# Latent attention with two accumulator sets in turn, and the next pair's projections in the idle set's PSUM banks

## The edit

Chunk n (counted through all pairs) accumulates in banks 4 and 5 if n is even and in 6 and 7 if it is odd. A projection goes into one of the two banks that the chunk then being accumulated does not use. The first product of a chunk no longer waits for the copy of the chunk before it, but for whatever last had its own two banks: the copy of two chunks ago, or a projection. A projection in turn waits for the copy of the chunk that had its bank. `pair_sides` places the two halves of each projection in consecutive units, on a grid of 63 places in the 144 units of a pair. The first place of a chunk is its unit 4 (of a pair's first chunk, which has only units 0 to 3, this is the next chunk's unit 0), and the last place in chunks 0 to 6 has its halves beside the first two units of the next chunk. The work that is computed is the same.

```diff
--- before.py
+++ after.py
@@ -56,6 +56,8 @@
 def pair_sides(NC, p):
 
 
+
+
     if p + 1 >= NP:
         return {}
     todo = []
@@ -63,11 +65,16 @@
         todo += [("K", c, 0), ("Q", c, 0), ("Q", c, 1)]
         if p % 2:
             todo += [("V", c, 0), ("V", c, 1)]
-    units = sum(4 * c + 4 for c in range(NC)) - 8
+    spots = []
+    for c in range(NC):
+        first = 2 * c * (c + 1)
+        last = first + 4 * c + 4 + (1 if c < NC - 1 else -1)
+        spots += range(first + 4, last, 2)
     sides = {}
     for i, unit in enumerate(todo):
+        spot = spots[i * len(spots) // len(todo)]
         for half in range(2):
-            sides.setdefault(4 + (2 * i + half) * units // (2 * len(todo)), []).append(unit + (half,))
+            sides.setdefault(spot + half, []).append(unit + (half,))
     return sides
 
 
@@ -397,6 +404,12 @@
         G = len(A2U)
         GP = G // NP
         LAG = 3
+
+        def side_bank(g, side):
+
+            p, c, u, nk = A2U[g - LAG]
+            return 6 - (p * NC + c) % 2 * 2 + side % 2
+
 
         ENDS = {g: i for i, g in enumerate(g for g, x in enumerate(A2U) if x[2] == x[3] - 1)}
 
@@ -662,6 +675,7 @@
 
             for b in range(8):
                 take(b)
+            drained.clear()
             e.wait_ge(sem["ones_set"], 2)
             side = 0
             for g in range(G + LAG):
@@ -685,7 +699,7 @@
                                        QB[s][h][:, c * 512 + o:c * 512 + 512], start=True, stop=True)
                     ins.then_inc(sem["sc_ps"], 1)
                     for kind, cc, i, half in SIDES[p].get(g % GP, []):
-                        b = 6 + side % 2
+                        b = side_bank(g, side)
                         side += half
                         if half == 0:
                             take(b)
@@ -713,12 +727,13 @@
                             e.wait_ge(sem["v0_sb"], 2 * (c + 1))
                         else:
                             e.wait_ge(sem["v_sb"], 2 * ((p // 2 - 1) * NC + c + 1))
-                        if n:
-                            e.wait_ge(sem["acc_sb"], n)
+                        for h in range(2):
+                            take(4 + n % 2 * 2 + h)
+                            drained[4 + n % 2 * 2 + h] = ("acc_sb", n + 1)
                     o = max(0, u - 4 * c) * 128
                     vo = u * 384 + (p % 2) * 192
                     for h in range(2):
-                        ins = e.matmul(bank(4 + h, o, 512), VB[p // 2 % 2][:, vo + h * 64:vo + h * 64 + 128],
+                        ins = e.matmul(bank(4 + n % 2 * 2 + h, o, 512), VB[p // 2 % 2][:, vo + h * 64:vo + h * 64 + 128],
                                        pt[(g - LAG) % 6][:, h * 512 + o:h * 512 + 512],
                                        start=(u == 0), stop=(u == nk - 1))
                     ins.then_inc(sem["pv_ps"], 1)
@@ -1221,7 +1236,7 @@
                     e.wait_ge(sem["pv_ps"], g - LAG + 3)
                     if n >= 2:
                         e.wait_ge(sem["atn_sb"], 2 * (n - 1))
-                    e.tensor_copy(out=accs[n % 2][:], in_=psum[:, 2048:3072]).then_inc(sem["acc_sb"], 1)
+                    e.tensor_copy(out=accs[n % 2][:], in_=psum[:, 2048 + n % 2 * 1024:3072 + n % 2 * 1024]).then_inc(sem["acc_sb"], 1)
 
 
             def tile_moments(L):
```

## The computation

```python
x = x + latent_attention(layernorm(x))      # (8, 4096, 1024); 16 heads, causal  <- the change is here
x = x + ffn(layernorm(x))                   # low-rank: U1, V1, gelu, U2, V2
x = x + window_attention(layernorm(x))      # 16 heads, window of 256
x = x + ffn(layernorm(x))

def latent_attention(x):
    c_q, c_kv = x @ W_DQ, x @ W_DKV                     # latents of width 256
    Q = concat(c_q @ W_UQ, rope(c_q @ W_QR))            # 64 + 32 per head
    K = concat(c_kv @ W_UK, rope(x @ W_KR) for all heads)
    V = c_kv @ W_UV                                     # 64 per head
    scores = clip(Q @ K.T, -80.0, 80.0)
    weights = softmax(where(causal, scores, -inf) / sqrt(96))
    return (weights @ V) @ W_O
```

## Baseline

| | |
|---|---|
| median of three runs | 3084.7 us |
| the profiled execution | 3071.88 us |
| its span on the slowest core | 3070.3 us (all cores 3053.4 to 3070.3 us) |
| TensorE matmuls busy | 2764.5 us, 90% |
| ScalarE busy | 2027.5 us, 66% |
| VectorE busy | 1770.5 us, 58% |
| GpSimd busy | 745.8 us, 24% |
| mean granted TensorE clock | 0.976 |
| units of the latent attention, first to last exponential | 168.0 to 1403.7 us |
| in a stretch of 200 us of them (1000 to 1200 us) | ScalarE 186.64, TensorE 177.63, VectorE 134.18, GpSimd 24.32 us busy; clock 0.99 |

### Profiler output for the unedited kernel

The page is one execution under the profiler, slowest core; times in us unless marked ns, Lnnn a source line. Parts: engine busy times, 40 slices in busy tenths (PEclk is TensorE's granted clock), DMA queues, the critical chain, the costliest instruction groups (busy, mean ns, idle before and its releaser), DMA issues.

```text
span 3070.3 us, 52347 instructions; the slowest of 8 cores (3053.4 to 3070.3 us)
## 1 busy us (share of the span) xinstructions
PE 2764.5 (90%) x14752; PEld 1219.7 (40%) x14752; DVE 1770.5 (58%) x3648; ACT 2027.5 (66%) x2564; POOL 745.8 (24%) x1039
## 2 busy tenths in 40 slices
PE   4879898889898988887999998999999997699999
PEld 2433343334333433333444443444444443244444
DVE  4756676666666666654545454666666655353543
ACT  2579999999999999994454453455555553345445
POOL 2311111111111111212313121233333323263431
PEclk9999999999999999998999999999999997799999
DMA  8300000000000000531432250111111103213221
GB/s 200 110 23 6 10 6 10 6 10 6 8 6 10 6 10 6 89 104 45 84 116 102 106 148 25 37 34 32 41 32 34 32 13 78 74 47 114 107 103 76
DMA packets 73423, 161.77 MB, mean 53 GB/s; under 512 B 8640, under 2 KB 42304, under 8 KB 73024
## 3 DMA queue, kind: packets, MB, share of 16 engines
q1 hardware_dynamic: 67392, 138.50, 13.5%
q0 software_dynamic: 5760, 19.93, 4.1%
HBM read 126.02 MB, written 50.33 MB: 57 GB/s over the span
## 4 chain that ended last, share of the span: by engine, by line
PE 73%; ACT 11%; DVE 7%; issue 5%; DMA 2%; POOL 1%; ACTq 0%; SPq 0%; DVEq 0%; POOLq 0%
PE psum L684 11%; PE psum L721 10%; ACT pt L990 9%; PE psum L740 8%; PE psum L775 7%; PE psum L765 7%; PE psum L852 4%; PE psum L833 3%; PE psum L842 2%; PE psum L917 2%; PE psum L878 2%; PE psum L874 2%; PE psum L583 2%; PE psum L754 2%; PE psum L787 2%
## 5 line engine op out<-in xcount | busy, mean ns | idle before, releaser
L990 ACT ACTIVATE pt<-psum 128x1024 bf16<-128x1024 f32 (+3 forms) x1152 | 1041.4, 949 | 74.5 <-PE psum L684 62.4
L684 PE MATMUL psum<-QB,KB 128*128 128x512 bf16 (+3 forms) x2304 | 649.0, 363 | 88.3 <-ACT pt L990 77.3
L721 PE MATMUL psum<-pt,VB 128*128 128x512 bf16 (+3 forms) x2304 | 647.5, 363 | 63.1 <-DVE accs L1224 45.9
L1209 DVE TENSOR_SCALAR pt<-pt 128x1024 bf16<-128x1024 bf16 x896 | 421.6, 482 | 356.4 <-ACT pt L990 354.2
L1026 ACT ACTIVATE hid<-psum,b_s 128x512 bf16<-128x512 f32 x512 | 349.4, 688 | 352.2 <-PE psum L765 347.2
L1449 POOL TENSOR_TENSOR atn<-accs,lnd 64x512 bf16<-64x512 f32 x128 | 165.6, 1293 | 1071.8 <-ACT lnd L1003 1048.0
L1334 DVE TENSOR_REDUCE mx<-psum 128x1 f32<-128x384 f32 (+2 forms) x512 | 254.9, 539 | 230.3 <-PE psum L878 211.8
L684 PEld LDWEIGHTS psum<-QB,KB 128*128 128x128 bf16 x2304 | 183.4, 97 | 424.5 <-issue 348.8
L721 PEld LDWEIGHTS psum<-pt,VB 128*128 128x128 bf16 x2304 | 216.7, 98 | 311.2 <-issue 111.9
L1107 ACT ACTIVATE pc<-psum 128x1024 bf16<-128x1024 f32 (+2 forms) x192 | 190.2, 991 | 213.7 <-PE psum L900 213.7
L765 PE MATMUL psum<-pl,W_v 128*128 128x512 bf16 x1024 | 305.7, 381 | 4.9 <-DVE atc L1349 3.9
(11 more groups left out here) (120 smaller groups left out, 3554.9 us busy)
## 6 DMA issues: line engine op xcount, KB each, us to landing
xa<-x SPq DMA_DIRECT2D x32, 512.0 KB, 5.6
att<-aD SPq DMA_DIRECT2D x16, 1024.0 KB, 8.0
xr<-x SPq DMA_DIRECT2D x32, 512.0 KB, 8.6
x2D<-xr SPq DMA_DIRECT2D x32, 512.0 KB, 2.6
xc<-x2D SPq DMA_DIRECT2D x32, 512.0 KB, 3.8
xr<-x2D SPq DMA_DIRECT2D x32, 512.0 KB, 7.8
out<-xr SPq DMA_DIRECT2D x32, 512.0 KB, 2.7
aD<-atn SPq DMA_DIRECT2D x64, 128.0 KB, 1.9
```

What stands on the lines that cost most here:

```text
L684: ins = e.matmul(bank((g % 2) * 2 + h, o, 512), KB[s][h][:, u * 128:u * 128 + 128], QB[s][h][:, c * 512 + o:c * 512 + 512], start=True, st ...
L721: ins = e.matmul(bank(4 + h, o, 512), VB[p // 2 % 2][:, vo + h * 64:vo + h * 64 + 128], pt[(g - LAG) % 6][:, h * 512 + o:h * 512 + 512], s ...
L990: e.activation(out=pt[g % 6][:].rearrange("p (h j) -> p h j", h=2)[:, :, o:512], in_=psum[:, (g % 2) * 1024:(g % 2) * 1024 + 1024] .rearra ...
L1209: e.tensor_scalar(out=pg, in0=pg, scalar1=P_HI, scalar2=P_LO, op0=ALU.min, op1=ALU.max).then_inc(sem["pt_rdy"], 1)
```

## Forecast, written ahead of the run

The prediction took ScalarE to bound the stage the change acts on. It set 8 us gained at the copy against 2 us lost to late projections: 6 us off about 3078, thus 3072 us, range 3042 to 3100.

## Measured

The kernel now needs 0.63% more time.

The change made the kernel slower by 0.63%: the ratio of the time after to the time before is 1.0063, with a 95% interval of 1.0037 to 1.0088. Over six runs the kernel after had a median of 3103.65 us (3094.17 to 3486.16). The ratio is formed from undisturbed executions alone (in the others the cores of one half of the chip, or of both, ran at a lower granted clock), so it is not the ratio of the medians of all runs (in the series of six the one before was 3139.1 us). The profiled execution of the kernel after took 3094.17 us, its cores 3074.9 to 3092.6 us.

The account below looks back on a forecast made before the run.

Parts of the forecast that it names:

- What bounds the stage: Latent attention: ScalarE sets the pace, its exponentials, waits and reciprocals making 1237 us, the whole stage; TensorE has slack, waiting 77.3 us.
- The wait for the copy is covered: Each chunk's first product: 45.9 us of waiting for the copy removed, little on the path, 8 us gained.
- The projections in the last place: At 20 of 64 chunk ends: next first product waits some 0.7 us more, 14 us on TensorE, 2 us on the path.
- the 1.9 us of reciprocals: At chunk ends: ScalarE's three reciprocal instructions take 1.9 us, in which TensorE catches up.
- The sum: Whole kernel: 6 us gained from about 3078 us, thus about 3072 us, no change.
- the strongest rival: Latent attention: ScalarE's 62.4 us of waiting are late echoes of copy waits; all 45.9 us come back, about 3030 us.

## Looking back

### Why the prediction was wrong

The main cause of the measured outcome is a fall of TensorE's granted clock. At 14 of the 64 chunk ends the first product of the next chunk now waits about 2.1 us for a key projection to be moved out of its bank, and at 12 of these (core 2) TensorE's granted clock then falls from 2.4 to 1.2 GHz, mostly for 3.4 us. With seven matmuls put into each of these waits, and nothing else changed, the product started as late after the copy as ever, the clock stayed up, and the stage of the latent attention fell from 1255.8 to 1242.6 us: 13.2 of the 20.0 us that the change had added to its 1235.8 us. The other 6.8 us come with the new places of the projections; put into the kernel before by themselves, these cost 7.1 us.

**What bounds the stage: right in the main, but the slack is not everywhere.** The prediction said that ScalarE sets the pace there and that TensorE has slack. The exponentials with their idle time and reciprocals do fill the stage. But ScalarE does an exponential every 0.957 us in the last pair, which has no projections, and a unit that holds half a projection takes TensorE 1.08 us. In such units TensorE sets the pace, before the change too (0.985 us from one exponential to the next in the sixth pair), and wherever its clock has fallen it does so again.

**The wait for the copy is covered: right, and more so than said.** The prediction gave its removal 8 of 45.9 us. With the new places, one kernel waited 50.2 us for the copy and took 1242.9 us, another did not wait for it at all, but 16.3 us for projections, had its clock kept up, and took 1242.6 us. In the pair without projections the chunks took 0.3 us less in all after the change. The reciprocals of ScalarE cover the wait. Moreover, the time that TensorE no longer spends waiting for the copy it spends waiting for ScalarE: with two sets and nearly the old places waits of 0.3 to 1.0 us for an exponential became waits of 1.60 us in the second chunks of six pairs, the clock fell at four of them, and the stage took 1240.4 us; with matmuls put in before that wait it took 1237.3 us.

**The projections in the last place: the step that failed.** The prediction saw that at 20 chunk ends VectorE would move a projection out only behind the copy, and that the next product would wait for both. The number of places was exact. It priced each at some 0.7 us more on TensorE, 14 us in all, "mostly covered", with 2 us left on the path. Two things were wrong with that price. The waits were longer, because a key projection is moved out by two instructions (0.67 and 0.69 us) and not by one: 14 waits of 2.1 us and 6 of about 1.3 us, 37.7 us together, some 23 us more than the 0.73 us that each end cost before. And the term left out how fast TensorE works after a wait: the wait itself was covered by the 1.9 us of reciprocals, as argued, but the work behind it ran at half speed, with a pair of matmuls at 1.06 instead of 0.59 us, and that no slack covered. In place of 2 us the term was 13.2 us, all of it the slow work behind the waits.

**Consecutive halves: not in the sum.** The prediction compared where the places lie about a chunk's end and not how they follow each other. A unit of scores and products takes TensorE 0.86 us, one with half a projection 1.08 us, which is more than ScalarE's 0.957 us. Before, halves stood some two to three units apart in pairs without values and one or two apart in those with; now the halves stand in two, and in places four, consecutive units, and in a stretch of the sixth pair the exponentials come 1.02 us apart instead of 0.985. With one set of accumulators and the new places the stage took 1242.9 us, and with the halves spread over the same stretches 1228.9 us, so the spacing was worth 14 us, though the new places cost only 7.1 us net against the old ones.

**The sum and the strongest rival.** The forecast was 6 us less and 3072 us; the stage took 20 us more, and the six runs had a median of 3103.65 us, just above the range of 3042 to 3100 us. The ratio of 1.0063 (1.0037 to 1.0088) is within 2%, as was held likeliest, but clearly on the slow side. The rival, that the 62.4 us for which ScalarE waits are the echo of the waits for the copy, falls too: with two sets and nearly the old places no product waited for a copy or a projection, and the stage took 1240.4 us, 4.6 us more than before and not some 46 us less.

The Trainium skill describes the fall in "TensorE: Matmul & The Clock Gate", section "HAM oscillation — how this bites in real kernels": waits between bursts of matmuls put the array back to its half clock, and the next burst starts slow. The trace agrees, with a granted clock of 0.50 behind a wait of 2.08 us; the page's case is a longer wait, for DMA, this one a short wait for an engine's semaphore.

### What to carry to other kernels

A wait taken off an engine that is not the bottleneck can come back somewhere else, as it did here, and in longer pieces: many waits of 0.7 us did no harm, fourteen of 2.1 us cost 13 us, because TensorE's clock fell at them. When a change lets a matmul wait for a buffer that another engine empties, count everything that engine does first, by its program order, and read the granted clock behind the wait; a few matmuls into an idle bank tell at once whether the wait or the clock is what costs. When side work makes some units of TensorE longer (1.08 us) than those of the engine that sets the pace (0.957 us), spread it evenly: four such units in a row against at most three, with the same work in the same stretches, made most of a difference of 14 us (in pairs without value projections it was two in a row against mostly one). The gain from spreading came out larger than anything that the second set of accumulators brought.

### What the runs showed of the hardware

TensorE's granted clock did not follow the length of a single wait alone. It fell behind 2.08 us of idle time, and within the second of two waits of 1.60 and 1.27 us with 0.9 us of work between them; it did not fall behind 0.77 and 1.27 us at the same place, nor behind 0.53 and 1.27 us. In the fifth pair it fell only 0.5 us into a wait of 2.52 us, behind shorter waits of 1.09 and 0.21 us. Nor is the same wait enough each time: behind the waits of 1.89 and 2.08 us in the first pair core 2 kept its clock, and of six pairs with the same two waits of 1.6 and 1.1 to 1.3 us it fell in four. Where it did not fall, the chunk took no longer than before. It can be down for 3.4 us while the wait that preceded it is 2.1 us, so the matmuls behind it pay more than the wait.

A masked clip on VectorE (128x128, two operands in SBUF), 0.283 us at the median, took up to 1.355 us in the kernel after. The six of the 512 that took over 0.6 us on core 2 all ended 0.15 us after a multiplication of the finished chunk on GpSimd that had run beside them. The Trainium skill says in "GPSIMD Engine Reference", section "1. Specifications", that GpSimd shares its SBUF interfaces with VectorE, with contention where a VectorE instruction has two SBUF inputs. The trace agrees, with 1.355 us instead of 0.283 us for such a clip; TensorE waits up to 1.27 us for it. The kernel before has seven such clips, and no run here took them away.
